# Graph attention with layer norm: weights multiplied by a reduce over pairs, the residual in place, and all five engine orders rewritten

## The chip, the cores and the metric

The kernel runs on the 8 cores of one Trainium2 chip. Each core works on 8 of the 64 graphs and shares nothing with the others but the weights it loads. The metric is the device time in microseconds (us) of the slowest core; lower is better. Engines are named as in the profile: PE is TensorE, DVE is VectorE, ACT is ScalarE, POOL is GpSimd, SP is SyncE, whose queue (SPq) issues all DMAs of this kernel.

## The reference

For each of 64 graphs with 128 nodes and 384 features the reference computes 12-head attention with an additive bias, the output projection, the residual and a layer norm, all in float32:

```python
q = (x @ Wq.T).reshape(b, n, 12, 32)
k = (x @ Wk.T).reshape(b, n, 12, 32)
v = (x @ Wv.T + bv).reshape(b, n, 12, 32)
bias = (adj + adj)[:, None]
scores = einsum('bqhd,bkhd->bhqk', q, k) * 384 ** -0.5 + bias
row_nonzero = any(scores != 0, axis=-1, keepdims=True)
scores = where(row_nonzero, scores, -inf)
p = nan_to_num(softmax(scores, axis=-1))
out = einsum('bhqk,bkhd->bqhd', p, v).reshape(b, n, 384) @ Wo.T + bo
x = layernorm(x + out)
```

A row of scores that is all zero thus gets probabilities of zero; otherwise a head's output is the unnormalised sum divided by the sum of its exponentials.

## The kernel before, in words

Each engine has a hand-written list of calls, one after the other, and semaphores hold them together. An engine runs its list strictly in order, so a call that waits holds back all calls behind it.

Projections run in three passes of float32r: x and the weights are split into a high part (ScalarE copies) and a low part (VectorE or GpSimd subtract), and TensorE sums high x high, high x low and low x high over three chunks of 128 features (lines 444 to 451). q and k are made for four graphs at a time and 128 of their features (index t), v and the output projection for one graph at a time. Each such stage takes one of two banks in turn by its place in the list `stages` (line 49), and may start when the stage two places earlier has been taken out of the bank (`take_bank`, line 453).

The first q and k projections go chunk by chunk as x0 lands (`project_first`, line 459): for chunk c first the high parts, then x low (VectorE, `x0_low`, line 796), then w low (VectorE, `w_low`, line 801).

The attention works in 24 cells, a cell being one graph and four heads, grouped in 6 bursts of 4. For a burst TensorE makes the scores (`scores`, line 502), VectorE adds the bias and takes the row maxima, one call per cell (`add_bias`, line 817, called a bias block below), ScalarE makes the exponentials and their sums, one call per cell (line 670), TensorE transposes the cell (`turn_probs`, line 516), ScalarE copies the transposed cell out (`copy_probs`, line 690), and TensorE multiplies a burst with v (`burst_times_v`, line 536). Five cells are transposed in blocks by VectorE and moved by DMA instead. GpSimd folds the biased scores (line 327), and VectorE reduces the folds to find rows of zeros (`find_zero_rows`, line 843).

The weight of a head and row is nonzero times 1/sum. For the first five bursts VectorE multiplies the two (`head_weights`, line 854, product in line 869), transposes the result in blocks, SyncE saves it to memory and loads it back spread out (lines 237 and 241), and VectorE multiplies the burst by it twice (`weigh_heads`, line 881: an exact and a high copy); GpSimd subtracts to get the low half (`low_heads`, line 365). The last burst is done in two halves through TensorE, ScalarE and VectorE (lines 549, 697, 891).

At the end, for each graph G, TensorE projects (`project_out`, line 565), VectorE adds x plus output bias (`residual`, line 906; GpSimd prepared x + bias in the tile xb, line 320), takes statistics (line 914), GpSimd makes the scale and shift (line 370), and GpSimd, ScalarE or, for graph 7, VectorE normalises; SyncE stores (line 268). The sums lie in a tile z of four slots, so the residual of graph G waits for the store of graph G - 4. w_o is loaded into z before its first use.

Of the kernel before, what the change touches and what calls it, by code (L numbers as in the profile page):

```python
# [10 lines left out]
ALU = mybir.AluOpType  # L11
# [5 lines left out]
P = 128  # L17
QUAD = 4
DMA = 16
# [3 lines left out]
Z = 4  # L23


def graph_attention_layernorm(nc, x_turned, x_rows, adj, w_qk, w_third, w_v, w_o, bv, bo, out):
# [22 lines left out]
    stages = [("q", 0, 1), ("k", 0, 1), ("q", 0, 2), ("k", 0, 2), ("v", 0), ("v", 1), ("v", 2), ("q", 1, 0),  # L49
              ("k", 1, 0), ("v", 3), ("k", 1, 1), ("k", 1, 2), ("q", 1, 1), ("q", 1, 2), ("v", 4), ("v", 5),  # L50
              ("v", 6), ("out", 0), ("v", 7), ("out", 1), ("out", 2), ("out", 3), ("out", 4), ("out", 5), ("out", 6),
              ("out", 7)]

    with ExitStack() as ctx:
# [49 lines left out]
        z_sb = sb("z", [P, Z, C])  # L104
# [16 lines left out]
        wo_raw = z_sb[:, 0:CK, :]  # L121
# [14 lines left out]
        stored = [sem(f"stored{n}") for n in range(Z)]  # L136
# [85 lines left out]
        def _(sp):  # L222
# [49 lines left out]
            for c in range(CK):  # L272
                load_x0(c)
                load_w(0, c)
            for c in range(CK):
                load_w(1, c)
# [12 lines left out]
            save_blocks(1)  # L289
            place_blocks(0)  # L290
            spread_weights(0)
            place_blocks(1)
            save_weights(1)
            save_blocks(2)
            save_blocks(3)
            place_blocks(2)
            spread_weights(1)
            save_blocks(4)
            save_weights(2)
            place_blocks(3)  # L300
            spread_weights(2)
            save_weights(3)
            place_blocks(4)
            spread_weights(3)
            save_weights(4)
            store(0)
            spread_weights(4)
# [7 lines left out]
            for n in range(Z):  # L315
                sp.wait_ge(stored[n], DMA * len(range(n, GRAPHS, Z)))

        @block.gpsimd
        def _(pool):
# [50 lines left out]
            def normalise(G):  # L370
# [16 lines left out]
                pool.tensor_scalar(z_sb[:, G % Z, :], z_sb[:, G % Z, :], rstd[n][:, 0:1], shift[n][:, 0:1],  # L387
# [9 lines left out]

            w_third_low()
            fold_scores(0, 0)
            wv_low()  # L400
            fold_scores(0, 1)
            split_x1(0)
            fold_scores(1, 0)
            split_x1(1)
            split_x1(2)
            fold_scores(1, 1)
            add_bo(0)
            add_bo(1)
            fold_scores(2, 0)
            add_bo(2)  # L410
            fold_scores(2, 1)
            wo_low()
            low_heads(0)
            fold_scores(3, 0)
            fold_scores(3, 1)
            low_heads(1)
            add_bo(3)
# [3 lines left out]
            add_bo(4)  # L421
            fold_scores(5, 0)
            add_bo(5)
            normalise(0)
            add_bo(6)
# [13 lines left out]
        def _(pe):  # L439
# [154 lines left out]
            scores(1)  # L594
            project_k(0, 2)
            turn_probs(1)
            project_v(0)
            turn_probs(2)
            scores(2)
            project_v(1)  # L600
            turn_probs(3)
            project_v(2)
            project_q(1, 0)
            turn_probs(5)
            project_k(1, 0)
            turn_probs(7)
            project_v(3)
            scores(3)
            project_k(1, 1)
            burst_times_v(0)  # L610
            turn_probs(9)
            project_k(1, 2)
            turn_probs(11)
            project_q(1, 1)
# [7 lines left out]
            turn_probs(15)  # L622
            burst_times_v(2)
            scores(5)
            turn_probs(16)
            project_v(6)
            project_out(0)
            turn_probs(17)
            project_v(7)
            turn_probs(18)  # L630
            project_out(1)
            turn_probs(19)
            burst_times_v(3)
            turn_probs(20)
            project_out(2)
            turn_probs(21)
            burst_times_v(4)
# [5 lines left out]
            turn_probs(23)  # L643
            project_out(5)
            last_times_v(1)
            turn_last_weights(1)
# [4 lines left out]
        def _(act):  # L651
# [65 lines left out]
            def normalise(G):  # L717
                n = G % 2
                act.wait_ge(shift_done, G + 1)
                act.activation(z_sb[:, G % Z, :], z_sb[:, G % Z, :], ACT.Identity, bias=shift[n][:, 0:1],  # L720
                               scale=rstd[n][:, 0:1]).then_inc(act_normed, 1)
# [14 lines left out]
            wv_high_parts()  # L736
            exponentials(1)
            copy_probs(0)
            x1_high_part(0)
            keep_q(0, 2)  # L740
            exponentials(2)
            copy_probs(1)
            exponentials(3)
            exponentials(4)
            x1_high_part(1)
            copy_probs(2)
            x1_high_part(2)
            exponentials(5)
            exponentials(6)
            copy_probs(3)  # L750
            exponentials(7)
            copy_probs(5)
            keep_q(1, 0)
            exponentials(8)
            copy_probs(7)
            exponentials(9)
# [298 lines left out]
```

## Time and profile before

| what | us |
|---|---|
| runs shown, median of 2 (each) | 93.91 (90.06, 97.77) |
| the profiled execution's own time | 89.85 |
| its span on the slowest core, core 4 | 88.1 |
| spans of all cores | 86.2 to 88.1 |

The span goes from the first to the last instruction of a core; the own time of an execution is that of the slowest core with what lies around the span. A timeline row gives the start in us from the span's start, the duration, the engine, the line, what is written and read, and in brackets the idle time ahead of it with what ended it. Matmuls overlap, so a matmul's duration is longer than the distance to the next one, which is the pace spoken of below. A wait of TensorE can stand at its weight load (PEld) or at the matmul (PE).

### The profile page before, as it was taken

To read this page: it belongs to the slowest core of one execution; us is meant where nothing else is said; L and a number is where in the kernel's file an instruction comes from. 1 tells how busy PE (TensorE), PEld (TensorE's weight loads), DVE (VectorE), ACT (ScalarE), POOL (GpSimd) and SP (SyncE) were. 2 spreads that over 40 slices of the span, in tenths; PEclk is the share of its full clock that TensorE was granted. 3 is DMA by queue.
4 is the path that set the end of the run, shared out by engine and by line. 5 is a ranking of instruction groups with operands and counts; after the bars stand their busy time and mean duration, and the time that the engine had idled before them with its cause. 6 is when DMAs were issued, how large, how long until landed. Compare 5 with 4: busy or idle time off the path is not lost.

```text
span 88.1 us, 2380 instructions; the slowest of 8 cores (86.2 to 88.1 us)
## 1 busy us (share of the span) xinstructions
PE 79.2 (90%) x732; PEld 66.7 (76%) x732; DVE 66.1 (75%) x293; ACT 63.8 (72%) x239; POOL 59.9 (68%) x77
## 2 busy tenths in 40 slices
PE   5995999999998999999999999999999995999600
PEld 5954778777987978887887898897999893878400
DVE  0045659908978995768999599999999949899840
ACT  5227528996999999999989976979199596027330
POOL 3000005999985999965998269994989984888640
PEclk9999999999999999999999999999999999999997
DMA  2779999998895006444715546000453312002434
GB/s 20 233 180 289 228 285 231 326 221 162 198 336 210 21 3 243 118 120 112 258 44 136 176 88 156 24 0 4 98 127 120 82 41 89 11 36 77 154 123 145
DMA packets 11297, 12.17 MB, mean 138 GB/s; under 512 B 1812, under 2 KB 8980, under 8 KB 11284
## 3 DMA queue, kind: packets, MB, share of 16 engines
q1 hardware_dynamic: 11284, 12.01, 48.9%
q8 instruction: 6, 0.10, 0.5%
q14 instruction: 7, 0.06, 0.2%
HBM read 9.04 MB, written 2.97 MB: 136 GB/s over the span
## 4 chain that ended last, share of the span: by engine, by line
POOL 30%; ACT 21%; DMA 19%; issue 15%; SPq 9%; DVE 1%; POOLq 1%; DVEq 0%
DMA x_raw<-x_turned 15%; ACT probs L685 14%; POOL folded L335 7%; POOL xT_lo L367 5%; POOL rstd L378 4%; POOL xb L325 4%; DMA weightT<-weight_rest 4%; POOL folded L340 3%; SPq L224 3%; ACT probsT L694 3%; POOL w_lo L362 2%; SPq L248 2%; ACT xT_hi L707 2%; POOL var_eps L373 2%; POOL shift L382 2%
## 5 line engine op out<-in xcount | busy, mean ns | idle before, releaser
L685 ACT ACTIVATE probs<-neg_scores,neg_max 128x128 f32<-128x128 f32 x96 | 37.3, 399 | 1.1 <-DVE neg_max L830 1.1
L830 DVE CUSTOM_DVE_ANT_0 neg_scores<-ps_scores,adj_sb 128x128 f32<-128x128 f32 x96 | 21.2, 284 | 4.9 <-PE ps_scores L511 3.7
L685 ACT ACTIVATION_READ_ACCUMULATOR probs<-neg_scores,neg_max 128x1 f32 x96 | 19.1, 199 | 0.0
L448 PE MATMUL ps_proj<-w_hi,xT_hi 128*128 128x384 f32 x48 | 17.6, 366 | 0.2 <-DVE v_sb L814 0.2
L335 POOL TENSOR_TENSOR folded<-neg_scores 128x512 f32<-128x512 f32 x12 | 15.5, 1288 | 1.6 <-DVE neg_max L830 1.5
L694 ACT ACTIVATE probsT<-ps_probsT 128x512 f32<-128x512 f32 x19 | 11.2, 592 | 7.1 <-PE ps_probsT L523 7.0
L450 PE MATMUL ps_proj<-w_lo,xT_hi 128*128 128x384 f32 x48 | 16.2, 337 | 0.0
L449 PE MATMUL ps_proj<-w_hi,xT_lo 128*128 128x384 f32 x48 | 16.1, 336 | 0.0
L523 PE MATMUL ps_probsT<-ident,probs 128*128 128x128 f32 x76 | 11.7, 276 | 0.3 <-ACT probsT L694 0.3
L523 PEld LDWEIGHTS ps_probsT<-ident,probs 128*128 128x128 f32 x76 | 8.8, 140 | 2.5 <-issue 1.2
L350 POOL TENSOR_TENSOR w_lo<-folded,w_hi 128x768 fp32r<-128x768 f32 x1 | 1.9, 1853 | 12.7 <-ACT w_hi L662 12.7
L448 PEld LDWEIGHTS ps_proj<-w_hi,xT_hi 128*128 128x128 f32 x48 | 9.0, 188 | 1.6 <-DVE v_sb L814 0.4
L448 PE MATMUL ps_proj<-xT_hi,w_hi 128*128 128x512 f32 x24 | 10.0, 416 | 0.0
L340 POOL TENSOR_TENSOR folded<-folded 128x256 f32<-128x256 f32 x12 | 8.8, 736 | 0.9
L450 PE MATMUL ps_proj<-xT_lo,w_hi 128*128 128x512 f32 x24 | 9.4, 393 | 0.0
L449 PE MATMUL ps_proj<-xT_hi,w_lo 128*128 128x512 f32 x24 | 9.4, 391 | 0.0
L449 PEld LDWEIGHTS ps_proj<-w_hi,xT_lo 128*128 128x128 f32 x48 | 9.1, 189 | 0.0
L450 PEld LDWEIGHTS ps_proj<-w_lo,xT_hi 128*128 128x128 f32 x48 | 9.0, 188 | 0.0
L367 POOL TENSOR_TENSOR xT_lo<-oT,xT_hi 128x512 fp32r<-128x512 f32 x5 | 6.4, 1288 | 3.4 <-DVE xT_hi L888 3.4
L325 POOL TENSOR_TENSOR xb<-xb,bo_row 128x384 f32<-128x384 f32 x8 | 8.1, 1012 | 0.0
L830 DVE DVE_READ_ACCUMULATOR2_ANT neg_max<- 128x1 f32 x96 | 7.9, 82 | 0.0
L511 PEld LDWEIGHTS ps_scores<-k_sb,q_sb 32*128 32x128 f32 x192 | 5.9, 186 | 1.5 <-issue 1.5
(79 smaller groups left out, 148.2 us busy)
## 6 DMA issues: line engine op xcount, KB each, us to landing
xb<-x_rows SPq DMA_DIRECT2D x2, 768.0 KB, 17.6
out<-z SPq DMA_DIRECT2D x8, 192.0 KB, 1.9
blocks_rest<-blocks SPq DMA_DIRECT2D x5, 256.0 KB, 2.4
probsT<-blocks_rest SPq DMA_DIRECT2D x20, 64.0 KB, 2.2
weightT<-weight_rest SPq DMA_DIRECT2D x20, 64.0 KB, 2.4
neg_scores<-x_turned SPq DMA_DIRECT2D x3, 256.0 KB, 4.9
neg_scores<-w_qk SPq DMA_DIRECT2D x6, 128.0 KB, 5.3
x_raw<-x_turned SPq DMA_DIRECT2D x1, 768.0 KB, 13.3
```

The source lines that it names most:

```text
L325: pool.tensor_tensor(xb[:, G, :], xb[:, G, :], bo_row[:, :], ALU.add).then_inc(xb_done, 1)
L335: pool.tensor_tensor(half[:, heads], neg_scores[b % 2][:, heads, 0:N // 2], neg_scores[b % 2][:, heads, N // 2:N], ALU.add).then_inc(halve ...
L340: pool.tensor_tensor(quarter[b % 2][:, heads], half[:, heads, 0:N // 4], half[:, heads, N // 4:N // 2], ALU.add).then_inc(quartered, 1)
L367: pool.tensor_tensor(weighted_heads(xT_lo, b), as_weighted(oT[:, :], b), weighted_heads(xT_hi, b).bitcast(FP32), ALU.subtract).then_inc(o_ ...
L448: pe.matmul(dst, lhs_hi(c), rhs_hi(c), start=(c == 0), stop=False)
L449: pe.matmul(dst, lhs_lo(c), rhs_hi(c), start=False, stop=False)
L450: mm = pe.matmul(dst, lhs_hi(c), rhs_lo(c), start=False, stop=(c == CK - 1))
L511: mm = pe.matmul(ps_scores[j][:, i * N:(i + 1) * N], q_sb[d, G // QUAD, t, tokens(G)], k_sb[d, G // QUAD, t, tokens(G)], start=True, stop= ...
L523: mm = pe.transpose(ps_probsT[:, j * N:(j + 1) * N], probs[:, s % PROBS, j, :], ident[:, :])
L685: ex = act.activation(of_head(probs[:, s % PROBS, :, :], s, j), scored, ACT.Exp, bias=neg_max[n][:, h:h + 1], scale=-1.0, accum_out=prob_s ...
L694: act.activation(probsT[:, s % PROBS_T, :, :].rearrange("p j n -> p (j n)"), ps_probsT[:, :], ACT.Copy).then_inc(pT_done, 1)
L830: op = dve.tensor_tensor_reduce(neg_scores[n][:, h, :], ps_scores[j][:, i * N:(i + 1) * N], adj_sb[:, G, :], -2.0, NEG_INIT, ALU.add, ALU.min,
```

## The change

Three things change.

The two factors of the weights, nonzero and the reciprocal, now lie side by side as pairs in one tile, `shares`, and the product of the first five bursts is a `tensor_reduce` with a multiplication over each pair, in place of a `tensor_tensor` over two tiles. The last burst keeps its product, with a stride of two.

The residual sums are written over x + bias in xb, and normalised and stored from there. The tile z goes, and with it the wait for an earlier store; w_o gets a tile of its own, and one semaphore counts all stores.

The lists of all five engines, and the list of stages, are in a new order. Of these lists the diff shows only the parts that are spoken of.

```diff
-    stages = [("q", 0, 1), ("k", 0, 1), ("q", 0, 2), ("k", 0, 2), ("v", 0), ("v", 1), ("v", 2), ("q", 1, 0),
-              ("k", 1, 0), ("v", 3), ("k", 1, 1), ("k", 1, 2), ("q", 1, 1), ("q", 1, 2), ("v", 4), ("v", 5),
-              ("v", 6), ("out", 0), ("v", 7), ("out", 1), ("out", 2), ("out", 3), ("out", 4), ("out", 5), ("out", 6),
+    stages = [("q", 0, 1), ("k", 0, 1), ("q", 0, 2), ("k", 0, 2), ("v", 0), ("v", 1), ("v", 2), ("v", 3),
+              ("k", 1, 0), ("q", 1, 0), ("k", 1, 1), ("k", 1, 2), ("q", 1, 1), ("q", 1, 2), ("v", 4), ("v", 5),
+              ("v", 6), ("v", 7), ("out", 0), ("out", 1), ("out", 2), ("out", 3), ("out", 4), ("out", 5), ("out", 6),
...
-        nonzero = [sb(f"nonzero{n}", [P, SLOTS]) for n in range(2)]
+        shares = [sb(f"shares{n}", [P, SLOTS, 2]) for n in range(2)]
+        nonzero, recip = ([pair[:, :, part] for pair in shares] for part in range(2))
-        recip = sb("recip", [P, SLOTS])
...
-        z_sb = sb("z", [P, Z, C])
+        wo_sb = sb("wo_raw", [P, CK, C])
...
             def store(G):
                 sp.wait_ge(*normalised(G))
-                sp.dma_start(out[G], z_sb[:, G % Z, :]).then_inc(stored[G % Z], DMA)
+                sp.dma_start(out[G], xb[:, G, :]).then_inc(stored, DMA)
...
             load_adj(0)
+            load_w(1, 2)
             sp.dma_start(w_third_raw, w_third).then_inc(w_third_loaded, DMA)
+            load_xb(0)
             sp.dma_start(wv_raw, w_v).then_inc(wv_loaded, DMA)
             sp.dma_start(bv_row[:, :], bv.to_broadcast([P, C])).then_inc(bv_loaded, DMA)
             sp.dma_start(x1_raw[:, :, :], x_turned[1].rearrange("c p n -> p c n")).then_inc(x1_loaded, DMA)
             sp.dma_start(wo_raw, w_o).then_inc(wo_loaded, DMA)
-            load_adj(1)
             sp.dma_start(bo_row[:, :], bo.to_broadcast([P, C])).then_inc(bo_loaded, DMA)
-            load_xb(0)
-            load_xb(1)
             save_weights(0)
             save_blocks(0)
+            spread_weights(0)
+            load_adj(1)
...
+            load_xb(1)
...
             low_heads(3)
+            normalise(0)
+            low_heads(4)
             normalise(1)
-            low_heads(4)
-            add_bo(7)
             normalise(2)
...
             project_out(3)
+            turn_probs(22)
             turn_last_weights(0)
-            turn_probs(22)
             last_times_v(0)
...
-                dve.tensor_tensor(nonzero[n][:, :], neg_max[n][:, :], score_sum[:, :], ALU.logical_or)\
+                dve.tensor_tensor(nonzero[n], neg_max[n][:, :], score_sum[:, :], ALU.logical_or)\
...
-                dve.reciprocal(recip[:, heads], prob_sum[n][:, heads]).then_inc(recip_done, 1)
+                dve.reciprocal(recip[n][:, heads], prob_sum[n][:, heads]).then_inc(recip_done, 1)
...
-                    dve.tensor_tensor(weight_pad[:, 0:SLOTS], nonzero[n][:, :], recip[:, :], ALU.mult).then_inc(padded, 1)
+                    dve.tensor_reduce(weight_pad[:, 0:SLOTS], shares[n][:, :, :], AX.X, ALU.mult).then_inc(padded, 1)
...
-                if G >= Z:
-                    dve.wait_ge(stored[G % Z], DMA * (G // Z))
-                dve.tensor_tensor(z_sb[:, G % Z, :], bank_of(("out", G))[:, 0:C], xb[:, G, :], ALU.add)\
+                dve.tensor_tensor(xb[:, G, :], bank_of(("out", G))[:, 0:C], xb[:, G, :], ALU.add)\
...
             x0_low(0)
+            x0_low(1)
             w_low(0, 0)
-            x0_low(1)
             w_low(0, 1)
...
+            weigh_last(1)
             statistics(5)
-            weigh_last(1)
             residual(6)
```

The first place is VectorE at the start of the program. The rows are its first instructions before; L798 writes the low parts of x0's chunks (`x0_low`), L803 those of the weights (`w_low`), and L808 keeps the first k.

```order
L929 MEMSET zeros 128x128
L798 TENSOR_TENSOR xT_lo<-neg_scores,xT_hi 128x512
L803 TENSOR_TENSOR w_lo<-neg_scores,w_hi 128x2x128
L798 TENSOR_TENSOR xT_lo<-neg_scores,xT_hi 128x512
L803 TENSOR_TENSOR w_lo<-neg_scores,w_hi 128x2x128
L798 TENSOR_TENSOR xT_lo<-neg_scores,xT_hi 128x512
L803 TENSOR_TENSOR w_lo<-neg_scores,w_hi 128x2x128 x2
L808 COPY k_sb<-ps_probsT 128x512
```

And these are they now, one line number further on:

```order
L928 MEMSET zeros 128x128
L799 TENSOR_TENSOR xT_lo<-neg_scores,xT_hi 128x512 x2
L804 TENSOR_TENSOR w_lo<-neg_scores,w_hi 128x2x128 x2
L799 TENSOR_TENSOR xT_lo<-neg_scores,xT_hi 128x512
L804 TENSOR_TENSOR w_lo<-neg_scores,w_hi 128x2x128 x2
```

The second chunk of x low has moved ahead of the first chunk of w low.

The second place is ScalarE from the second cell's exponentials on. In the rows before, L685 are the exponentials of a cell, L694 the copy of a transposed cell (cells 0, 1, 2 here), L707 the high part of a chunk of x1, L711 that of w_v, L667 keeps a q.

```order
L685 ACTIVATE probs,prob_sum<-neg_scores,neg_max 128x128 x4
L694 ACTIVATE probsT<-ps_probsT 128x512
L707 ACTIVATE xT_hi<-x_raw 128x512
L667 ACTIVATE q_sb<-ps_proj 128x512
L685 ACTIVATE probs,prob_sum<-neg_scores,neg_max 128x128 x4
L694 ACTIVATE probsT<-ps_probsT 128x512
L685 ACTIVATE probs,prob_sum<-neg_scores,neg_max 128x128 x4
L685 ACTIVATE probs,prob_sum<-neg_scores,neg_max 128x4x32 x4
L707 ACTIVATE xT_hi<-x_raw 128x512
L694 ACTIVATE probsT<-ps_probsT 128x512
L707 ACTIVATE xT_hi<-x_raw 128x512
```

Now, again one line further on:

```order
L686 ACTIVATE probs,prob_sum<-neg_scores,neg_max 128x128 x4
L695 ACTIVATE probsT<-ps_probsT 128x512
L712 ACTIVATE w_hi<-probsT 128x1152
L686 ACTIVATE probs,prob_sum<-neg_scores,neg_max 128x128 x4
L668 ACTIVATE q_sb<-ps_proj 128x512
L695 ACTIVATE probsT<-ps_probsT 128x512
L708 ACTIVATE xT_hi<-x_raw 128x512
L695 ACTIVATE probsT<-ps_probsT 128x512
L686 ACTIVATE probs,prob_sum<-neg_scores,neg_max 128x128 x4
L686 ACTIVATE probs,prob_sum<-neg_scores,neg_max 128x4x32 x4
```

The copy of cell 2 stood between the second and third chunk of x1, behind the exponentials of cells 3 and 4; it now stands behind the first chunk and ahead of those exponentials.

The third place is VectorE around the weights of burst 3 and the taking out of v 6. Before: L861 to L871 are those weights, the ISA rows one bias block, L814 takes v 6 out of its bank (`keep_v`).

```order
L861 RECIPROCAL recip<-prob_sum1 128x16
L869 TENSOR_TENSOR weight_pad<-nonzero1,recip 128x16
L871 STREAM_TRANSPOSE weight_blocks<-weight_pad 128x32
...
L830 ISA neg_scores1,neg_max1<-ps_scores3,adj_sb 128x128
L830 ISA neg_max1 128x1
L814 TENSOR_TENSOR v_sb<-ps_proj0,bv_row 128x384
```

Now the two rows of L815 take out v 5 and v 6, L888 and L889 weigh burst 2, and the weights that follow (L862 to L872) are those of burst 4, with the reduce in L870:

```order
L815 TENSOR_TENSOR v_sb<-ps_proj1,bv_row 128x384
L888 TENSOR_TENSOR oT<-ps_o,weightT0 128x512
L889 TENSOR_TENSOR xT_hi<-ps_o,weightT0 128x512
L815 TENSOR_TENSOR v_sb<-ps_proj0,bv_row 128x384
L849 TENSOR_REDUCE score_sum<-folded 128x16
L852 TENSOR_TENSOR shares0<-neg_max0,score_sum 128x16
L862 RECIPROCAL shares0<-prob_sum0 128x16
L870 TENSOR_REDUCE weight_pad<-shares0 128x16
L872 STREAM_TRANSPOSE weight_blocks<-weight_pad 128x32
```

Taking out v 6 stood behind the weights of burst 3; it now stands ahead of those of burst 4, and the weights of burst 3 have been made before.

## Rows read from the trace of the kernel before

**Rows 1.** Cores: span and mean granted TensorE clock of the slowest core.

```profile
core 4: 88.1 us, clock 0.993
```

**Rows 2.** The page's part 1: busy us of each engine, share of the span.

```profile
PE 79.2 (90%) x732; PEld 66.7 (76%) x732; DVE 66.1 (75%) x293; ACT 63.8 (72%) x239; POOL 59.9 (68%) x77
```

**Rows 3.** Waits, core 4: who waited for whom, us in total, times, longest.

```profile
PE ps_o L462 <- ACT w_hi L658: 1.0, 1, 1.0
PE ps_o L530 <- DVE xT_hi L888: 0.9, 1, 0.9
...
PEld ps_proj L448 <- DVE v_sb L814: 0.4, 1, 0.4
...
PEld ps_proj L448 <- DVE xT_lo L904: 0.3, 1, 0.3
...
PE ps_probsT L523 <- ACT probsT L694: 0.3, 1, 0.3
...
PEld ps_proj L448 <- POOL xT_lo L367: 0.2, 1, 0.2
```

**Rows 4.** Timeline of PE at the start: last of chunk 0, first of chunk 2.

```profile
6.17 0.40 PE L462 MATMUL ps_probsT<-xT_hi,w_lo 128*128 128x512 f32 x1
...
9.10 0.47 PE L462 MATMUL ps_o<-xT_hi,w_hi 128*128 128x512 f32 x1
```

**Rows 5.** Timeline at the start, ACT, then DVE.

```profile
6.53 0.63 ACT L654 ACTIVATE xT_hi<-neg_scores 128x512 fp32r<-128x512 f32 x1 [1.74 <-DMA neg_scores<-x_turned]
...
7.19 0.69 DVE L798 TENSOR_TENSOR xT_lo<-neg_scores,xT_hi 128x512 fp32r<-128x512 f32 x1 [1.77 <-ACT xT_hi L654]
7.80 0.42 DVE L803 TENSOR_TENSOR w_lo<-neg_scores,w_hi 128x256 fp32r<-128x256 f32 x1
```

**Rows 6.** Timeline around the transposes of cell 3, PE, then ACT.

```profile
27.29 0.34 PE L450 MATMUL ps_proj<-w_lo,xT_hi 128*128 128x384 f32 x1
27.93 0.63 PE L523 MATMUL ps_probsT<-ident,probs 128*128 128x128 f32 x4 [0.30 <-ACT probsT L694]
...
27.20 0.58 ACT L694 ACTIVATE probsT<-ps_probsT 128x512 f32<-128x512 f32 x1
```

**Rows 7.** Timeline around v 6 and the weights of burst 3, PE, DVE, POOL.

```profile
57.55 0.42 PE L448 MATMUL ps_proj<-w_hi,xT_hi 128*128 128x384 f32 x1
...
59.21 0.36 PE L448 MATMUL ps_proj<-w_hi,xT_hi 128*128 128x384 f32 x1
...
59.02 0.99 DVE L869 TENSOR_TENSOR weight_pad<-nonzero,recip 128x16 f32<-128x16 f32 x1
...
60.99 0.55 DVE L814 TENSOR_TENSOR v_sb<-ps_proj,bv_row 128x384 f32<-128x384 f32 x1
...
58.98 1.01 POOL L325 TENSOR_TENSOR xb<-xb,bo_row 128x384 f32<-128x384 f32 x1
```

**Rows 8.** Groups by line (busy us, mean ns), and line 848: ns min/median/max.

```profile
L869 DVE TENSOR_TENSOR weight_pad<-nonzero,recip 128x16 f32<-128x16 f32 x5 | 2.9, 584 | 0.2
...
L848 DVE TENSOR_REDUCE score_sum<-folded x6: 644/674/682, 24.1 to 69.6; 128x16 f32<-128x512 f32 x6
```

**Rows 9.** Timeline of the end, DVE, then ACT.

```profile
64.53 0.18 DVE L869 TENSOR_TENSOR weight_pad<-nonzero,recip 128x16 f32<-128x16 f32 x1
...
73.05 0.68 DVE L888 TENSOR_TENSOR xT_hi<-ps_o,weightT 128x512 fp32r<-128x512 f32 x1
...
79.60 0.56 DVE L917 BATCH_NORM_STATS2 bn<-z 128x6 f32<-128x384 f32 x1
...
73.11 0.58 ACT L694 ACTIVATE probsT<-ps_probsT 128x512 f32<-128x512 f32 x1
```

**Rows 10.** Windows, core 4: busy us by engine, PEclk, DMA share, GB/s.

```profile
84.00:86.00 2.00, 0.00 (x0) 0.00 (x0) 0.70 (x3) 0.71 (x1) 0.79 (x3) 1.00 0.38 139
```

**Rows 11.** Chain that ended last (start us, us, what), and tile xb's landing times.

```profile
7.24 13.30 DMA x_raw<-x_turned
...
DMA to landing us min/median/max: 16.7/17.6/18.6
```

More of the change, by code:

```diff
@@ L135, in graph_attention_layernorm @@
         x1_loaded = sem("x1_loaded")
-        stored = [sem(f"stored{n}") for n in range(Z)]
+        stored = sem("stored")
         zeros_set, consts_set = sem("zeros_set"), sem("consts_set")
@@ L269, in store @@
                 sp.wait_ge(*normalised(G))
-                sp.dma_start(out[G], z_sb[:, G % Z, :]).then_inc(stored[G % Z], DMA)
[L272 to L276, printed above, removed]
+                sp.dma_start(out[G], xb[:, G, :]).then_inc(stored, DMA)
+            load_x0(0)
+            load_w(0, 0)
+            load_x0(1)
+            load_w(0, 1)
+            load_x0(2)
+            load_w(0, 2)
+            load_w(1, 0)
+            load_w(1, 1)
             load_adj(0)
+            load_w(1, 2)
             sp.dma_start(w_third_raw, w_third).then_inc(w_third_loaded, DMA)
+            load_xb(0)
             sp.dma_start(wv_raw, w_v).then_inc(wv_loaded, DMA)
@@ L314, in _ @@
             store(7)
-            for n in range(Z):
-                sp.wait_ge(stored[n], DMA * len(range(n, GRAPHS, Z)))
+            sp.wait_ge(stored, DMA * GRAPHS)
         @block.gpsimd
@@ L594, in _ @@
             scores(1)
+            turn_probs(1)
             project_k(0, 2)
-            turn_probs(1)
+            turn_probs(2)
             project_v(0)
-            turn_probs(2)
-            scores(2)
             project_v(1)
@@ L602, in _ @@
             project_v(2)
+            scores(2)
+            project_v(3)
+            project_k(1, 0)
+            turn_probs(5)
             project_q(1, 0)
-            turn_probs(5)
-            project_k(1, 0)
             turn_probs(7)
-            project_v(3)
+            project_k(1, 1)
             scores(3)
-            project_k(1, 1)
             burst_times_v(0)
@@ L622, in _ @@
             turn_probs(15)
+            scores(5)
             burst_times_v(2)
-            scores(5)
             turn_probs(16)
             project_v(6)
-            project_out(0)
             turn_probs(17)
@@ L719, in normalise @@
                 act.wait_ge(shift_done, G + 1)
-                act.activation(z_sb[:, G % Z, :], z_sb[:, G % Z, :], ACT.Identity, bias=shift[n][:, 0:1],
+                act.activation(xb[:, G, :], xb[:, G, :], ACT.Identity, bias=shift[n][:, 0:1],
                                scale=rstd[n][:, 0:1]).then_inc(act_normed, 1)
@@ L770, in _ @@
             copy_probs(14)
+            exponentials(17)
             copy_probs(15)
-            exponentials(17)
+            exponentials(18)
             copy_probs(16)
-            exponentials(18)
             exponentials(19)
@@ L778, in _ @@
             exponentials(20)
+            exponentials(21)
             copy_probs(19)
-            exponentials(21)
+            exponentials(22)
             copy_probs(20)
+            exponentials(23)
             copy_probs(21)
-            exponentials(22)
-            exponentials(23)
+            copy_last_weights(0)
             copy_probs(22)
-            copy_last_weights(0)
             copy_probs(23)
@@ L878, in head_weights @@
                 dve.tensor_tensor(weight_rows[:, :].rearrange("p (h d) -> p h d", d=D)[:, heads, :],
[L879 removed]
+                                  spread(nonzero[n]), spread(recip[n]), ALU.mult).then_inc(weight_done, 1)
             def weigh_heads(b):
@@ L981, in _ @@
             add_bias(19)
+            keep_v(4)
             find_zero_rows(3)
-            keep_v(4)
+            head_weights(3)
+            add_bias(20)
+            add_bias(21)
+            keep_v(5)
             weigh_heads(2)
-            keep_v(5)
-            add_bias(20)
-            head_weights(3)
-            add_bias(21)
             keep_v(6)
-            residual(0)
-            add_bias(22)
-            statistics(0)
             find_zero_rows(4)
@@ L995, in _ @@
             keep_v(7)
+            add_bias(22)
+            add_bias(23)
+            residual(0)
+            statistics(0)
+            weigh_heads(3)
             residual(1)
-            add_bias(23)
-            weigh_heads(3)
-            statistics(1)
-            residual(2)
             find_zero_rows(5)
             head_weights(LAST, 0)
+            residual(2)
             weigh_heads(4)
+            statistics(1)
+            head_weights(LAST, 1)
+            statistics(2)
             residual(3)
-            statistics(2)
-            statistics(3)
             weigh_last(0)
             residual(4)
-            head_weights(LAST, 1)
+            statistics(3)
             statistics(4)
             residual(5)
+            weigh_last(1)
             statistics(5)
-            weigh_last(1)
             residual(6)
```

108 lines of the change are left out of this document (53 added, 55 removed).

## Prediction

> **What bounds the kernel now.** I read the cores first [rows 1]: core 4 is the slowest, 88.1 us from first to last instruction; the profiled execution's own time is 89.85 us, so 1.75 us lie around the span. Then the busy times [rows 2]: TensorE leads with 79.2 us. So I went to the waits and kept those of TensorE [rows 3]. They are few and short: 1.0 us at the start (w high 1, behind the late second chunk of x0), 0.3 at the transposes of cell 3, 0.4 at v of graph 7, 0.9 at the last burst's first half, 0.2 inside output projection 4 (low half from GpSimd) and 0.3 inside output projection 7 (low half from VectorE). Its timeline shows the same from the other side: apart from these, the next matmul starts as the last leaves. TensorE therefore sets the end, and a new order is worth only the TensorE waits that it removes or adds. What comes behind the last matmul (residual, statistics, normalisation, store) keeps its steps.
>
> **The change part by part: the start.** VectorE made x low 0, w low (0,0), then x low 1. Now x low 1 stands ahead of w low (0,0), and x low 1 waits for ScalarE's x high 1, which ends at 6.53 + 0.63 = 7.16 [rows 5]. TensorE's last two matmuls of chunk 0 read w low (0,0); the second of them ran at 6.17 [rows 4]. Now VectorE does x low 1 at 7.19 and starts w low (0,0) at 7.80, where w low (0,1) started before [rows 5], and ends it 0.42 later at 8.22. TensorE then runs the two that are left, 8.28 to 8.84, and the six of chunk 1 at a pace of 0.23 each, to 10.23. Chunk 2 began at 9.10 [rows 4], without a wait, so TensorE is **1.1 us later**, and since it is dense from there on, so is all behind it. On VectorE only the rest of this chain is queued behind x low 1. A core whose chunk 2 lands late hides part of it; core 4 does not. TensorE's idle time here grows from 1.0 to about 2.1 us. It is idle for all of 84 to 86 too, and the granted clock reads 1.00 there [rows 10], so I count no lower clock.
>
> **Cell 3.** ScalarE ran x1 high 1 just ahead of the copy of cell 2's transposed probabilities (27.20 to 27.78), and the transposes of cell 3, which need that bank, started at 27.93 [rows 6]. The matmul ahead of them started at 27.29, and at a pace of 0.17 its place was free at 27.46: 0.47 us lost. Now the copy stands right behind x1 high 0, ahead of three sets of exponentials. The wait goes: **-0.45**. What is late next there is x1 itself (the loads, below).
>
> **v of graph 7.** Its bank came free with keeping v 6 (VectorE, 60.99). That stood behind the weights of burst 3, whose product took 0.99 us from 59.02 while GpSimd ran the add of 58.98 [rows 7]. In the new list of stages the bank is that of v 5. Counted from the end of burst 5's scores, VectorE now runs two bias blocks and one keep. Between 60.01 and 60.99 lay one bias block and a transpose, so a block takes at most 0.98: 2 x 0.98 + 0.55 = 2.5 us. TensorE runs burst 2, two sets of transposes and v 6, and v 6 alone takes 1.66 (57.55 to 59.21 [rows 7]); a burst is about 1.0 and a set of transposes 0.35 to 0.41, so about 3.4. v 5 is kept 0.9 us ahead: **-0.4**.
>
> **The products by tensor_reduce.** The five products take 584 ns on the mean, from 0.18 us (the one at 64.53 [rows 9]) to 0.99 and more; the tensor_reduce of line 848 takes 644 to 682 ns in all six uses [rows 8], though GpSimd is busy beside most of them. So the product over two tiles waits for GpSimd, and the reduce does not. A reduce over 32 elements a partition isn't in the trace. It lies between 0.18, the undisturbed product, and 0.67 us, the reduce over 512. I take 0.2, as its operand is nearer the first: 5 x (0.58 - 0.20) = 1.9 us of VectorE time, beside TensorE, and worth nothing on the path beyond the 0.4 above. At 0.67 it costs 5 x 0.09 = 0.45 us, hidden in the same way: v 5 has 0.9 us to spare.
>
> The Trainium skill (SBUF — State Buffer, Who interferes with whom) says that a VectorE instruction with two SBUF inputs contends with a GpSimd instruction that reads SBUF, and that a reduce never does; the trace agrees, by the 0.99 of line 869 and the steady 644 to 682 ns of line 848. Its page VectorE: DVE Perf Modes (Rules for kernel authors) speaks against the change: it calls tensor_reduce the slowest VectorE operation and advises restructuring. By that rule the products are at the upper end of the bounds, and the sum below stays as it is.
>
> **Residual over x plus bias.** Add, statistics and normalisation keep engine and size; only the tile is another. The removed wait, for a store of four graphs earlier, shows nowhere among the waits, so nothing goes. w_o gets a tile of its own, at no cost.
>
> **The end.** Burst 4's weights were multiplied at 64.53, and their round trip through memory ended so late that VectorE's second product with them started at 73.05 [rows 9]. Now two bias blocks, a residual and its statistics stand behind these weights instead of ahead, so they leave some 2 us earlier, and GpSimd's low half of burst 4 is there before output 4 asks: **-0.2**. The 0.9 us ahead of the last burst do not go. They ended with that product, 73.05 + 0.68 = 73.73, but ScalarE's copy of cell 22 ended at 73.11 + 0.58 = 73.69 [rows 9], 0.04 us sooner, and takes its place. The transposes of the last weights now stand between, and their copy ahead of cell 22's: **+0.1**. VectorE's last weighing stood behind statistics 5 (0.56 from 79.60 [rows 9], and the aggregate); now it stands ahead, and output 7 doesn't wait: **-0.3**. GpSimd normalises graph 1 later, behind its last low half; at graph 7 it is free again by the old durations, with some 0.2 us to spare.
>
> **The sum.** 1.1 - 0.45 - 0.4 - 0.2 + 0.1 - 0.3 = -0.15 us on core 4: a span of 87.95, and with the 1.75 around it **89.7 us**, against 89.85 for the same execution. The median of the runs shown, 93.91, lies between two, 90.06 and 97.77; the profiled execution is of the first kind, and so is the forecast.
>
> **The loads.** Half of xb (768 KB) now goes ahead of w_v, the v bias, x1, w_o and the output bias. Taken in order, xb's halves landed at 10.8 + 16.7 = 27.5 and 11.5 + 18.6 = 30.1 [rows 11], 2.6 us apart. At the other end, the 3712 KB up to and with x1 were in at 20.54 [rows 11] and issued from 0.7 on, 187 KB a us, which makes 4.1 us for 768 KB. I take 2.6, xb's own. x1 then lands at 23.1, and ScalarE, with the 1.1 us of the start, asks at about 23.2. The exponentials of cell 3 end 2.6 us behind x1 (x1 high, a copy, four exponentials), and TensorE asks for them at 27.2, so x1 has until 24.6: at 4.1 us it just makes it, and both ends cost nothing. On SyncE, half of adj and the other half of xb now stand behind the first weights' save and spread; both are asked for some us after they would land.
>
> **Rivals.**
> A. The start costs nothing, since chunk 2 lands late, or another wait there ends last anyway. For it: every core has its own landings. Against: on core 4 chunk 2 starts without a wait. The gains remain: 89.85 - 1.25 = 88.6 us.
> B. The start costs its 1.1 us and the gains fail, because a second wait ends at each place, as at cell 22, 0.04 us apart. 89.85 + 1.1 = 90.95 us.
> C. x1 shares the DMA engines with xb rather than following it, and comes near 27, where the first half of xb came before. Everything past 24.6 delays cell 3 and all behind it: 27.0 - 24.6 = 2.4, and 89.7 + 2.4 = 92.1 us, slower. It decides from 24.6 on and makes 2% at 26.55. Against: x1 landed 7 us ahead of xb, in the order of issue [rows 11].
> D. The change doesn't do what it says: the reduces wait for GpSimd as the products did. Then VectorE is up to 1.0 us later at v 5, which has 0.9. 89.7 to 89.9 us.
>
> **How the numbers follow.** Forecast 0.50, A 0.18, B 0.18, C 0.10, D 0.04. The forecast's own range is 89.1 to 90.3. The whole range goes from A, with 0.3 below it, past B to 91.3; it leaves out C and the edges of A and B. 2% is 1.8 us, about what a measurement of this kernel can tell from no change. Faster, under 88.05, is a third of A: 0.06. Slower, over 91.65, is C and a little of B: 0.12. The rest is 0.82.
>
> **What would show it.** Right: a TensorE wait for VectorE that ends near 8.3 us and chunk 2 near 10.2; no wait at cell 3, at v 7, in outputs 4 and 7; about 1 us left ahead of the last burst; x1 landed between 23 and 24.6; five reduces alike near 0.2 us. Chunk 2 at 9.1, waits that stay, x1 past 24.6, or reduces that differ as the products did would each prove its step wrong; over 91.65 or under 88.05 us the forecast as a whole is wrong.

## The result, and the profile after

The changed kernel is slower: the ratio of its times to those of the kernel before is **1.0321, 95% interval [1.0242, 1.0401]**, some 2.9 us on 90.3. The prediction, 89.7 us with a range to 91.3, is wrong. (The ratio leaves out slow runs, in which one die lags at a lower clock or the time is over 1.5% above the kernel's fastest; the profiled execution, 93.69 us, lies just above that bound, and over all runs the medians are 94.02 and 90.25 us.) The cores of the profiled execution differ:

```profile
core 2: 87.2 us, clock 0.989
...
core 4: 89.3 us, clock 0.965
...
core 7: 91.9 us, clock 0.952
```

Core 4 took 88.1 us before, at a clock of 0.993 [rows 1]. Its TensorE waits now, the answer to [rows 3] (who waited for whom, us in total, times, longest; the third is the warm-up's and was there before):

```profile
PE ps_o L463 <- DVE w_lo L804: 2.3, 1, 2.3
...
PE ps_proj L449 <- POOL xT_lo L369: 1.4, 1, 1.4
PE ps_scores L443 <- DVE zeros L928: 1.0, 1, 1.0
```

The waits of [rows 3] at cell 3, at the last burst and inside the outputs are gone. (The weight load's wait for v, 0.4 there, is 1.6 now, but it lies inside the late wait below: VectorE keeps v 6 behind the heads that it waits for.) Two waits stand in their place, one at the start and one late. All eight cores have both of them: 0.3 to 2.8 us for w low, 0.8 to 2.2 us for GpSimd's low heads.

**The start.** The timelines of PE and DVE on core 4 (start us, us, instruction), against [rows 4, 5]:

```profile
5.64 0.39 PE L463 MATMUL ps_probsT<-xT_lo,w_hi 128*128 128x512 f32 x1
8.32 0.79 PE L463 MATMUL ps_o<-xT_hi,w_lo 128*128 128x512 f32 x1 [2.29 <-DVE w_lo L804]
8.91 0.63 PE L463 MATMUL ps_probsT<-xT_hi,w_lo 128*128 128x512 f32 x1
9.34 0.63 PE L463 MATMUL ps_o<-xT_hi,w_hi 128*128 128x512 f32 x1
...
11.66 0.40 PE L463 MATMUL ps_o<-xT_hi,w_hi 128*128 128x512 f32 x1
```

```profile
7.24 0.69 DVE L799 TENSOR_TENSOR xT_lo<-neg_scores,xT_hi 128x512 fp32r<-128x512 f32 x1 [2.18 <-ACT xT_hi L655]
7.85 0.76 DVE L804 TENSOR_TENSOR w_lo<-neg_scores,w_hi 128x256 fp32r<-128x256 f32 x2
```

VectorE is where the prediction put it (7.85 against 7.80), and so is the end of the wait (8.32 against 8.28). But then a matmul comes every 0.43 us instead of every 0.23, until 11.05, and chunk 2 starts at 11.66 instead of 10.23. The window says why: the ninth column, ahead of the DMA share, is the granted clock.

```profile
8.00:10.00 2.00, 1.68 (x4) 1.39 (x5) 1.26 (x4) 1.32 (x4) 0.00 (x0) 0.50 0.99 324
```

0.50 is the lower of the clock's two levels, 1.2 GHz. The same pace follows the wait on cores 0, 6 and 7, on core 7 for 5.7 us. On cores 1, 2, 3 and 5 the matmuls behind the wait keep 0.23.

**Between the two waits** the forecast's places hold. The transposes of cell 3 start 0.18 us behind the matmul ahead of them (0.64 in [rows 6]), and v of graph 7 starts 0.36 us behind the transposes ahead of it, no more than those take; the bank is free [rows 7]. PE, core 4:

```profile
28.39 0.34 PE L451 MATMUL ps_proj<-w_lo,xT_hi 128*128 128x384 f32 x1
28.57 0.60 PE L524 MATMUL ps_probsT<-ident,probs 128*128 128x128 f32 x4
...
60.90 0.60 PE L524 MATMUL ps_probsT<-ident,probs 128*128 128x128 f32 x4
61.26 0.42 PE L449 MATMUL ps_proj<-w_hi,xT_hi 128*128 128x384 f32 x1
```

The five reduces are alike to 1 ns (ns min/median/max), where [rows 8] had a mean of 584. And x1 lands 15.1 us after its issue at 7.87, at 23.0; the forecast said 23.1, from [rows 11].

```profile
L870 DVE TENSOR_REDUCE weight_pad<-shares x5: 185/186/186, 31.8 to 65.0; 128x16 f32<-128x32 f32 x5
```

```profile
DMA to landing us min/median/max: 15.1/15.1/15.1
```

**The late wait**, backwards on core 4. TensorE stands 1.42 us ahead of output projection 0, whose low heads GpSimd splits at 63.52; GpSimd waits for VectorE's heads of burst 2, and VectorE for their weights:

```profile
64.93 0.41 PE L449 MATMUL ps_proj<-w_hi,xT_hi 128*128 128x384 f32 x1 [1.42 <-POOL xT_lo L369]
```

```profile
63.52 1.26 POOL L369 TENSOR_TENSOR xT_lo<-oT,xT_hi 128x512 fp32r<-128x512 f32 x1 [3.35 <-DVE xT_hi L889]
```

```profile
48.42 0.21 DVE L872 STREAM_TRANSPOSE weight_blocks<-weight_pad 128x32 f32<-128x32 f32 x1
...
62.15 0.69 DVE L888 TENSOR_TENSOR oT<-ps_o,weightT 128x512 f32<-128x512 f32 x1 [1.80 <-DMA weightT<-weight_rest]
```

These weights left VectorE at 48.63, but came back only at 62.1. SyncE's queue shows where they stood (L234 loads the second half of xb, L252 saves blocks, L265 places them, L238 saves weights, L247 spreads them):

```profile
42.97 0.43 SPq L234 DMA_DIRECT2D xb<-x_rows  x1
43.45 0.43 SPq L252 DMA_DIRECT2D blocks_rest<-blocks  x1
43.92 2.12 SPq L247 DMA_DIRECT2D weightT<-weight_rest  x4
49.07 2.66 SPq L265 DMA_DIRECT2D probsT<-blocks_rest  x4
51.77 0.43 SPq L252 DMA_DIRECT2D blocks_rest<-blocks  x1
52.25 0.52 SPq L238 DMA_DIRECT2D weight_rest<-weight_blocks  x1
...
54.07 3.66 SPq L265 DMA_DIRECT2D probsT<-blocks_rest  x8
57.83 2.68 SPq L247 DMA_DIRECT2D weightT<-weight_rest  x4
```

The save of blocks 2 is issued at 43.45, right behind 768 KB of xb, and lands 5.6 us later, the longest of the five saves of blocks:

```profile
DMA to landing us min/median/max: 2.2/2.3/5.6
```

Until then SyncE cannot place them (49.07), and in its queue the saves of blocks 3 and of the waiting weights stand behind that placing. Then two placings, eight DMAs, stand ahead of the spread.

### The profile page after: what moved, and what is told of

Read it like the earlier page. It is cut to its first block, busy times and chain, and to the rows that moved or that the text cites. A ratio compares the mean times of both kernels' runs of the same rounds, so it can differ in the third digit from the quotient of the medians.

```text
span 91.9 us, 2378 instructions; the slowest of 8 cores (87.2 to 91.9 us)
## 1 busy us (share of the span) xinstructions
PE 80.7 (88%) x732; PEld 69.0 (75%) x732; DVE 63.9 (70%) x293; ACT 63.4 (69%) x239; POOL 59.9 (65%) x77
## 4 chain that ended last, share of the span: by engine, by line
POOL 34%; PE 29%; issue 18%; ACT 6%; DMA 6%; DVE 3%; SPq 1%; POOLq 1%; ACTq 0%
POOL folded L337 8%; DMA neg_scores<-x_turned 6%; POOL xb L327 6%; POOL xT_lo L369 5%; PE ps_proj L463 5%; ACT probs L686 5%; POOL rstd L380 4%; PE ps_proj L449 4%; PE ps_o L463 4%; POOL folded L342 3%; PE ps_proj L451 3%; PE ps_proj L450 3%; PE ps_probsT L463 3%; PE ps_probsT L524 3%; POOL xT_lo L347 3%
## 5 line engine op out<-in xcount | busy, mean ns | idle before, releaser
L686 ACT ACTIVATION_READ_ACCUMULATOR probs<-neg_scores,neg_max 128x1 f32 x96 | 18.5, 192 | 0.0
```

Of the source, the lines that this page charges most:

```text
L686: ex = act.activation(of_head(probs[:, s % PROBS, :, :], s, j), scored, ACT.Exp, bias=neg_max[n][:, h:h + 1], scale=-1.0, accum_out=prob_s ...
```

## The experiments

Theory 1: the start costs most, by its wait and by the lowered clock. Theory 3: the load of xb's second half in the middle of the program makes the late chain late. The rivals are named in each expectation. All ratios are to the kernel before, with 95% intervals; 1% is 0.9 us.

### Each cost undone

**e1_start_back**, the changed kernel with VectorE's first order as before:

```diff
-            x0_low(1)
             w_low(0, 0)
+            x0_low(1)
```

> The changed kernel with one thing undone: VectorE makes w low (0,0) ahead of x low 1 again. Theory 1 (the start costs most: on cores 0, 4, 6 and 7 of the changed kernel TensorE waited 1.8 to 2.8 us and then ran at half the clock, and the last matmul of chunk 2 started 1.9 to 4.4 us later than before): the wait for w low and the lowered clock go on every core, matmuls of chunk 0 and 1 keep the pace of 0.23 us, and the time falls from about 93.1 to 90.4 to 91.2 us, ratio to the kernel before 1.00 to 1.012. Theory 2 (the late wait for GpSimd's low heads costs most): it stays at 92 us or more, ratio 1.02 or more. Both: the late TensorE wait for GpSimd, 0.8 to 2.2 us in the changed kernel, stays.

Measured: 1.0254 [1.0166, 1.0343]. The wait for w low is gone, the pace is 0.23 us behind chunk 0's wait on all cores, but only 0.7% comes back. Theory 1 as the main cause falls. The late wait for GpSimd's low heads grew instead on cores 1, 2, 4, 5 and 6, by 0.1 to 0.6 us, went or shrank on cores 0 and 7, and five cores now wait 0.5 to 1.8 us for placed blocks as well. On cores 1 and 4 the clock reads 0.50 for a while behind these late waits. The rows fit a load that is in the way of a TensorE that now comes sooner.

**e3_xb1_early**, the changed kernel with one load moved:

```diff
+            load_xb(1)
             save_weights(0)
...
             place_blocks(1)
-            load_xb(1)
             save_blocks(2)
```

> The changed kernel with one thing undone: the load of the second half of xb is issued ahead of the first weights' save, as before, instead of in the middle of the blocks' and weights' round trips. Theory 3 (that load, 768 KB, fills the DMA engines just when save of blocks 2, spread of weights 1 and the chain behind them are issued, so the save of weights 2 leaves 3.6 us after they are ready): the save of blocks 2 lands in about 2 us instead of 5.6, the weights of burst 2 land before VectorE asks, the TensorE wait for GpSimd (0.8 to 2.2) is gone or under 0.3, and the time falls by 1 to 2 us to 91 to 92, ratio 1.01 to 1.02. Theory 4 (the order of SyncE's queue alone makes the weights late: two placings of blocks ahead of the spread): the wait stays above 0.8 us and the time at 93. The start keeps its wait and its lowered clock by both.

Measured: 0.9995 [0.9951, 1.0040]. One DMA's place in the queue is worth 3.3%, more than the whole loss, and more than expected. The wait for GpSimd's low heads is gone on six cores, and 0.2 and 0.5 us on two; the start keeps its wait of 1.3 to 2.5 us.

**e4_start_back_xb1_early** has both edits.

> The changed kernel with both undone: w low (0,0) first, and the second half of xb loaded early. If theories 1 and 3 are the whole of the loss and the forecast's four gains (0.45 + 0.4 + 0.2 + 0.3, less 0.1) are real, the time is 88.5 to 89.3 us, ratio 0.98 to 0.99. If the gains are not there: 90 to 90.6, ratio 1.00. If only one of the two costs is real, it stays with the better of the two runs that undo one each.

Measured: 0.9885 [0.9835, 0.9935], 90.08 us at the median: faster than both kernels, if by little. SyncE on core 4 of e1, then of e4, which differ by the place of that load alone:

```profile
42.45 0.43 SPq L234 DMA_DIRECT2D xb<-x_rows  x1
42.93 0.43 SPq L252 DMA_DIRECT2D blocks_rest<-blocks  x1
...
50.10 1.74 SPq L265 DMA_DIRECT2D probsT<-blocks_rest  x4
...
59.17 3.23 SPq L247 DMA_DIRECT2D weightT<-weight_rest  x4
```

```profile
41.77 0.43 SPq L252 DMA_DIRECT2D blocks_rest<-blocks  x1
...
44.21 1.80 SPq L265 DMA_DIRECT2D probsT<-blocks_rest  x4
...
53.97 2.04 SPq L247 DMA_DIRECT2D weightT<-weight_rest  x4
```

From the save of blocks 2 to their placing it is 7.2 us with the load ahead and 2.4 without it; the spread of weights 2 leaves at 59.17 and at 53.97.

### Is it the traffic or the queue?

**e12_xb1_other_queue**, the changed kernel with that load issued by ScalarE:

```diff
# SyncE
-            load_xb(1)
...
# ScalarE
+            act.dma_start(xb[:, QUAD:2 * QUAD, :], x_rows[:, QUAD:2 * QUAD, :]).then_inc(xb_loaded[1], DMA)
             exponentials(12)
```

> The changed kernel with the load of xb's second half issued at about the same time (43 to 44 us) from ScalarE instead of SyncE, so that it stands in another queue. If the blocks and weights behind it are late because they follow it in the order of one queue: the save of blocks 2 lands in 2 to 3 us, the TensorE wait for GpSimd is under 0.5, ratio 1.00 to 1.01. If they are late because 768 KB keep the DMA engines busy, whichever queue they come by: the save lands in 4 us or more, the wait stays, ratio 1.02 to 1.035.

Measured: 1.0359 [1.0265, 1.0453]. ScalarE's queue, SyncE's, and the wait, core 4:

```profile
42.89 0.41 ACTq L760 DMA_DIRECT2D xb<-x_rows  x1
```

```profile
43.49 0.44 SPq L252 DMA_DIRECT2D blocks_rest<-blocks  x1
...
51.25 1.74 SPq L265 DMA_DIRECT2D probsT<-blocks_rest  x4
```

```profile
PE ps_proj L448 <- POOL xT_lo L368: 2.3, 1, 2.3
```

The load is in another queue, and the save of blocks 2 takes 7.8 us all the same. So it is the traffic, and not the order in SyncE's queue. The Trainium skill (DMA: Bandwidth & Descriptors, Issuing engines are not separate DMA queues) says that DMAs of all issuing engines run on the same 16 DMA engines and interleave, and that another issuer saves only issue time; the trace agrees, by these 7.8 us.

**e7_spread2_first**, the changed kernel with the weights ahead of the blocks:

```diff
+            spread_weights(2)
             place_blocks(3)
             place_blocks(4)
-            spread_weights(2)
```

> The changed kernel with one thing moved: the spread of weights 2 is issued ahead of the placings of blocks 3 and 4 (the second half of xb stays in the middle). Theory 3 (the load of xb delays the whole chain): the save of weights 2 still leaves 3 us late; the spread is issued some 3.7 us earlier, so the TensorE wait for GpSimd goes, but what the blocks feed comes later, a wait for blocks 3 or 4 stays or grows, and the ratio is 1.015 to 1.03. Theory 4 (the queue's order alone): the late waits go, ratio 1.00 to 1.01, as with xb early.

Measured: 1.0693 [1.0618, 1.0769]. Theory 4 falls. The wait for GpSimd goes, and TensorE waits 2.4 to 3.9 us on the eight cores, by the rows for placed blocks on seven of them and for VectorE's v on core 0. This costs more than was expected; the waits are longer than those that went, and the clock fell behind them on every core. How the loss divides between the two is not shown. The rows are those of core 3, PE and then the windows (the clock is the ninth column):

```profile
62.24 1.94 PE L531 MATMUL ps_o<-probsT,v_sb 128*32 128x128 f32 x32 [3.89 <-DMA probsT<-blocks_rest]
```

```profile
60.00:62.00 2.00, 0.00 (x0) 0.00 (x0) 0.95 (x7) 0.00 (x0) 0.78 (x2) 0.66 0.30 75
62.00:64.00 2.00, 1.76 (x32) 1.51 (x32) 0.00 (x0) 0.00 (x0) 0.00 (x0) 0.50 0.40 108
```

With xb in the way neither of the two orders tried saves the chain; what is put first makes the other late.

### The start, delay and clock apart

**e2_before_new_start**, the kernel before with the new order of the start alone (the reverse of e1's diff).

> The kernel before with one thing of the change: VectorE makes x low 1 ahead of w low (0,0). Theory 1: some cores lose the clock after the longer wait, chunk 2 ends 2 to 4 us later there, and the time is 91.8 to 93, ratio 1.02 to 1.03. The forecast's own term (1.1 us, no lower clock): 91.3, ratio 1.012, and every core at the pace of 0.23 us after the wait. Theory 2 (the start matters little): ratio under 1.005.

Measured: 1.0214 [1.0139, 1.0290]. So the order alone is slower. PE on core 4:

```profile
5.53 0.39 PE L462 MATMUL ps_probsT<-xT_lo,w_hi 128*128 128x512 f32 x1
7.77 0.73 PE L462 MATMUL ps_o<-xT_hi,w_lo 128*128 128x512 f32 x1 [1.85 <-DVE w_lo L803]
...
11.28 0.40 PE L462 MATMUL ps_o<-xT_hi,w_hi 128*128 128x512 f32 x1
```

The pace behind the wait is 0.43 us again, here and on cores 0, 2 and 5, and on core 6 from the fifth matmul on; chunk 2 starts at 11.28. **e6_before_start_filled** fills the wait:

```diff
+                if (t, c) == (0, 0):
+                    warm_up(8)
                 pe.wait_ge(w_split, w_count(t, c))
```

> The kernel before with the new start order (ratio 1.021 alone) and 8 matmuls of zeros more, placed where TensorE waits for w low (0,0), some 1.8 us of work on tiles that nothing reads. If idling there is what lowers the clock: every core keeps 0.23 us a matmul behind the wait, chunk 2 ends near 11.3 to 12 on all, and the ratio falls to 1.005 to 1.012, the bare delay of 0.4 to 1.3 us. If the clock falls for another reason, or the delay alone costs: ratio 1.02 as without them, or more where the extra matmuls outlast the wait.

Measured: 1.0121 [1.0061, 1.0180]. The filling (recorded as 16) and what follows, core 4:

```profile
6.50 1.95 PE L442 MATMUL ps_scores<-zeros 128*128 128x128 f32 x16
8.21 0.47 PE L462 MATMUL ps_o<-xT_hi,w_lo 128*128 128x512 f32 x1
...
10.14 0.40 PE L462 MATMUL ps_o<-xT_hi,w_hi 128*128 128x512 f32 x1
```

The wait ends 0.44 us later than in e2, and chunk 2 starts 1.14 us sooner. No core runs at 0.43 behind it. So TensorE kept its clock on all eight cores where it worked through the wait, and lost it on five of them where it idled. By these two runs the delay costs 1.2%, 1.1 us, which includes what the filling outlasts the wait, and the clock the other 0.9%. But the intervals overlap, and 0.9% is no more than the noise of the difference: that the clock falls is shown, its price is not settled. **e15_xb1_early_filled** does the same to e3:

> The changed kernel with the second half of xb early (ratio 0.9995, w low (0,0) still behind x low 1) and 8 matmuls of zeros more where TensorE waits for it. If the lowered clock costs beside the delay here too: pace 0.23 us behind the wait on every core and ratio 0.990 to 0.995. If the delay alone sets the loss: ratio 0.998 to 1.002.

Measured: 0.9957 [0.9915, 1.0000]. The pace holds on all cores; the gain of 0.4% lies between the two expectations, and the intervals don't part them. So what the clock alone costs in the changed kernel's time stays open; delay and clock together are e3 against e4, 1.1%.

### The reduce and the loads

**e5_before_reduce**, the kernel before with the new tile `shares` and the reduce alone. (The expectations say four products; there are five, and all are edited.)

```diff
-                    dve.tensor_tensor(weight_pad[:, 0:SLOTS], nonzero[n][:, :], recip[:, :], ALU.mult).then_inc(padded, 1)
+                    dve.tensor_reduce(weight_pad[:, 0:SLOTS], shares[n][:, :, :], AX.X, ALU.mult).then_inc(padded, 1)
```

> The kernel before with one thing of the change: the four products of the weights by tensor_reduce over pairs. Forecast's step: the five last steps alike near 0.19 us instead of 0.18 to 1.2; on the path only the wait at v of graph 7 (0.4 us on core 4) shrinks, so the time is 89.8 to 90.6 of 90.3 to 90.6, ratio 0.994 to 1.000. Rival: the reduce gives the weights enough lead to take the wait of the last burst too: ratio 0.985 to 0.99.

Measured: 0.9958 [0.9915, 1.0000], as the forecast's step had it.

**e9_xb0_late** is e4 with the first half of xb, too, behind the output bias.

> The changed kernel with w low (0,0) first and both halves of xb behind the output bias, as before (with the first half ahead of w_v and x1: ratio 0.9885). Forecast's step (the first half ahead delays x1 by some 2.6 us, which is hidden): x1 lands near 20.5 instead of 22 to 23, the short TensorE waits for w_v's low half (0.2 to 0.4) go, and the ratio is 0.984 to 0.989. Rival (the early half is what helps, by keeping add bias work off later stretches): ratio above 0.992.

Measured: 0.9890 [0.9847, 0.9933], 89.82 us. Neither a cost nor a gain of the early half of xb shows, within some 0.7%.

**e10_product** is e4, and **e13_xb0_late_product** e9, with the products by tensor_tensor again, on the new tile:

```diff
-                    dve.tensor_reduce(weight_pad[:, 0:SLOTS], shares[n][:, :, :], AX.X, ALU.mult).then_inc(padded, 1)
+                    dve.tensor_tensor(weight_pad[:, 0:SLOTS], nonzero[n], recip[n], ALU.mult).then_inc(padded, 1)
```

> The kernel with w low (0,0) first and the second half of xb early (ratio 0.9885), with one part of the change undone: the four products by tensor_tensor of the two tiles' columns again. If the reduce is what the new order needs: some products take 0.4 to 1.2 us beside GpSimd, up to 2 us of VectorE in all, weights are saved later, and the ratio rises to 0.992 to 0.998. Forecast's step (VectorE is beside the path, only v of graph 7 counted, and the new list of stages gives that 0.9 us to spare): ratio 0.986 to 0.991, same within the interval.

Measured: no verdict; the six times, from 90.42 to 99.46 us with a median of 92.09, lie too far apart.

> The kernel with w low (0,0) first and both halves of xb behind the output bias (ratio 0.989), with the four products by tensor_tensor of the two tiles' columns again. Forecast's step (the reduce is worth nothing beyond one wait that the new list of stages removes by itself): ratio 0.986 to 0.992. Rival (long products beside GpSimd make weights and low heads late, as single cores of the run before showed with TensorE waits of 0.8 to 1.0 us for GpSimd): ratio 0.995 to 1.005, with such a wait on most cores.

Measured: 0.9995 [0.9949, 1.0042] against 0.9890 with the reduce. The rival holds: in the new order the reduce is worth 1.05%, by the two intervals between 0.4 and 1.7%. Its products on core 7 of e13, then on core 4 of e10:

```profile
L870 DVE TENSOR_TENSOR weight_pad<-shares x5: 213/767/1381, 29.4 to 63.3; 128x16 f32<-128x16 f32 x5
```

```profile
L870 DVE TENSOR_TENSOR weight_pad<-shares x5: 209/618/1210, 31.6 to 64.4; 128x16 f32<-128x16 f32 x5
```

The median product takes 0.56 to 0.77 us in e13, the reduce 0.19. The new tile gives the products a stride of two, but together the five take about what they took before: 2.5 to 3.0 us on seven cores of e13 and 3.8 on core 7, against 2.8 to 2.9. TensorE waits 0.5 to 2.2 us for GpSimd's low heads on five cores of e13, and 0.2 to 1.0 us on five cores of e9. Such a wait is in both, so the rows show the direction and not the whole 0.95 us. The Trainium skill (SBUF — State Buffer, Who interferes with whom) says that a VectorE instruction with two SBUF inputs contends with a GpSimd instruction that reads SBUF, and that a reduce does not; the trace agrees, by 185 to 189 ns for every reduce of e9's eight cores.

## Why the prediction was wrong

The ledger undoes one part after another, so its entries add up to the loss: the second half of xb in the middle +3.3% (changed kernel against e3), the start +1.1% (e3 against e4), all the rest of the change -1.15% (e4). The shares depend on the order: undone first, the start gives 0.7%, and the load then 3.7%.

- **The step that failed: "half of adj and the other half of xb now stand behind the first weights' save and spread; both are asked for some us after they would land."** This asks only when xb itself is needed. What follows it on the DMA engines was not priced: a save that takes 5.6 us instead of about 2, and behind it the queue in which each step waits for the one ahead. It cost some 3 us, and it stands in no rival. Rival C had the right mechanism, traffic in front of something urgent, at the other half of xb, and there x1 landed in time.
- **The start, +1.1 us: the delay was right, the clock was not.** The wait ended at 8.32 for 8.28, and e6 measures 1.2%. "I count no lower clock" was read from [rows 10], where TensorE is idle at the end with a granted clock of 1.00. That was no proof: the next two microseconds of the same trace, with TensorE still idle, read 0.72 (the row below), and in the changed kernel, in the stretch behind a wait of 2.29 us, the clock read 0.50, and chunk 2 came 1.4 us later than the forecast. In the kernel before, the 0.9% between e2 and e6 is the only price measured for it, no larger than its noise. Rival A, a start that costs nothing, falls with e2.

```profile
86.00:88.00 2.00, 0.00 (x0) 0.00 (x0) 0.00 (x0) 0.00 (x0) 0.00 (x0) 0.72 0.37 133
```

- **Cell 3, v of graph 7, outputs 4 and 7: the waits went**, as the changed kernel's traces show. But their sum of -1.25 us did not come from the orders alone: e13, which holds the new orders (the start and both loads of xb apart) and the residual in place, but the old product, is at 0.9995. By the end of the list a wait for low heads takes back what the places gave. That was rival B's mechanism, though not at the places it named. In e4, with the reduce, the waits at these places are gone on core 4, and three others of 0.3 us stand there instead, for ScalarE's exponentials and GpSimd's low halves. That e4's gain, 1.04 us, comes near the forecast's 1.25 is thus in part luck. Two terms were also too large: at outputs 4 and 7 the weight load's waits of 0.2 and 0.3 were counted, but in the kernel before they put off the matmuls, at a pace of 0.17, by only 0.08 and 0.19 us.
- **The last burst: the 0.9 us that were to stay went.** The forecast had the copy of cell 22 take the place of VectorE's product, and +0.1. But the first half of that burst doesn't wait for cell 22 (`last_times_v`, line 557 of the kernel before): in the changed kernel, core 4, it starts ahead of that copy. With the heads earlier the wait goes, in e4, e9 and e13 too, on all cores; it stood on cores 4 and 5 alone before.

```profile
75.69 0.64 PE L531 MATMUL ps_o<-probsT,v_sb 128*32 128x128 f32 x16
76.08 0.59 ACT L695 ACTIVATE probsT<-ps_probsT 128x512 f32<-128x512 f32 x1
```

- **The reduce: the duration was right (0.186 for 0.2), its worth was not.** "Worth nothing on the path beyond the 0.4 above" took VectorE to be off the path. In the new order it is worth 1.05%, 0.95 us: by the waits for low heads, the weights' chain (VectorE, memory and back, VectorE, GpSimd, TensorE) is what ends last there. In the kernel before it is worth 0.4 us (e5, from 0 to 0.8). Rival D, reduces that wait for GpSimd, falls: all take 0.185 to 0.189.
- **The loads ahead of x1** came as worked out: 23.0 for 23.1, and e9 against e4 shows no cost of the early half. That adj's other half, too, stands later was not run by itself.
- **The residual in place** was never run by itself; with the new orders it is inside e13's 0.9995, so if it costs anything, the orders give it back.

## What to carry to other kernels

When a load moves, ask what is issued behind it as well as who needs it: 768 KB that nobody waits for cost 3% here, because a save of 256 KB behind them was the first link of a chain. Price a new wait of TensorE with the clock behind it, from a row where it works after idling and not from one where it only idles; filling the wait kept the clock on all cores here, though its gain lay within the noise. An engine that waits for nothing at its own rows may still feed the chain that ends last through memory; follow the round trip before pricing its work at zero.

## What was not expected of the hardware

Idle waits of 1.8, 2.3, 2.3 and 2.8 us at the start (cores 0, 4, 6 and 7 of the changed kernel) were each followed by the pace of 1.2 GHz, for 2.7 to 5.7 us. The cores that had run at 0.43 us a matmul just before their wait (1, 2 and 5, waits of 0.7 to 1.3 us) came out of it at 0.23. That is no rule either: in e3 cores 0, 3 and 6, too, had run at 0.43 us before waits of 1.8 to 2.1 us, came out at 0.23, and fell back to 0.43 some 1.1 to 1.4 us later. And in e1 core 0 waited 2.29 us, as long as core 4 of the changed kernel, but behind two more matmuls, and kept 0.23. Late in the program, waits of 0.9 to 2.3 us on the eight cores of e12 left the clock at 1.00, and waits of 2.4 to 3.9 on the eight cores of e7 did not; nor did one of 1.8 on core 5 of the changed kernel. What decides between them these runs don't settle.
